# Plain gathers into a freed buffer, added on DVE or POOL, with regrouped scales and a reordered two-expert routing

## What was changed

- `gather` no longer adds and no longer writes X: it lands in `xn[:, tile, 0:D]`, which is free once the scatters have read it. So POOL first waits for the last 16 scatters to land. The result is added to X by an instruction over a whole batch: by DVE in a0 (batches 0, 1) and in a1 (all), by DVE in attention for batches 2 and 3 and by POOL there for batches 4 to 7.
- a0 measures and scales only batches 0 and 1 (`FIRST`). Attention scales batches 2 and 3 after the front of stage 0, and batches 4 to 7 (`LATER` on), which it measures then too, at the end of stage 2. `EARLY` still says which gathers a0 issues.
- In a1 the groups are `GATHERED` (four batches, two, one, one) instead of `NORMS`, and DVE norms one tile of each batch instead of two.
- In b0 and b1 the routing reads the logits in PSUM itself; three steps become one (`pick * NEG + logits`), the memsets of `restart` come first, and the four steps of the gates come after `slot` instead of before the scan.

```diff
-EARLY = 6
+FIRST, LATER, EARLY = 2, 4, 6
+GATHERED = ((0, 4), (4, 6), (6, 7), (7, 8))
...
         def gather(pool, pos, b):
             for tile in range(BT * b, BT * (b + 1)):
-                pool.indirect_dma_start(X[:, tile, :], None, slot_y, bass.IndirectOffsetOnAxis(ap=pos[:, tile:tile + 1], axis=0),
-                                        compute_op=ALU.add).then_inc(gathered(b)[0], 16)
+                pool.indirect_dma_start(xn[:, tile, 0:D], None, slot_y, bass.IndirectOffsetOnAxis(ap=pos[:, tile:tile + 1], axis=0)) \
+                    .then_inc(gathered(b)[0], 16)
+
+        def batch_of(ap, b):
+            return ap[:, BT * b:BT * (b + 1), 0:D]
...
-                front = Front(scope, f"{name}_next", True, wgB, (6, 7), 2) if name == "a1" else None
+                front = Front(scope, f"{name}_next", True, wgB, (6, 7), 1, GATHERED) if name == "a1" else None
...
                         if shared:
-                            own(v.tensor_copy(score[:], logits))
-                            own(v.tensor_reduce(best[:], over_experts(score[:]), AX.X, ALU.max))
-                        else:
-                            own(v.tensor_reduce(best[:], over_experts(logits), AX.X, ALU.max))
+                            own(v.memset(restart[:], 1.0))
+                            own(v.memset(restart[:, :, 0:1], 0.0))
+                        own(v.tensor_reduce(best[:], over_experts(logits), AX.X, ALU.max))
...
-                            first_of_best(pick[:], score[:], best[:])
-                            own(v.tensor_scalar(work[:], pick[:], -1.0, 1.0, ALU.mult, ALU.add))
-                            own(v.tensor_tensor(score[:], score[:], work[:], ALU.mult))
-                            own(v.scalar_tensor_tensor(flat(score[:]), flat(pick[:]), NEG, flat(score[:]), ALU.mult, ALU.add))
+                            first_of_best(pick[:], logits, best[:])
+                            own(v.scalar_tensor_tensor(score[:], pick[:], NEG, logits, ALU.mult, ALU.add))
                             own(v.tensor_reduce(gate[1][:], over_experts(score[:]), AX.X, ALU.max))
                             first_of_best(pick2[:], score[:], gate[1][:])
                             v.tensor_tensor(other[:], gate[1][:], best[:], ALU.subtract).then_inc(centred, 1)
-                            own(v.memset(restart[:], 1.0))
-                            own(v.memset(restart[:, :, 0:1], 0.0))
-                            v.wait_ge(exped, 1)
-                            own(v.tensor_scalar(best[:], other[:], 1.0, None, ALU.add))
...
-                            own(v.tensor_tensor(gate[1][:], gate[0][:], other[:], ALU.mult))
...
                         own(v.tensor_tensor(slot[:], rank[:], sum_from, ALU.add))
+                        if shared:
+                            v.wait_ge(exped, 1)
+                            own(v.tensor_scalar(best[:], other[:], 1.0, None, ALU.add))
...
+                            own(v.tensor_tensor(gate[1][:], gate[0][:], other[:], ALU.mult))
...
                         def measure(b):
                             v.wait_ge(*gathered(b))
+                            own(v.tensor_tensor(batch_of(X, b), batch_of(X, b), batch_of(xn, b), ALU.add))
...
                         if first:
-                            for b in range(EARLY):
+                            for b in range(FIRST):
                                 measure(b)
-                            early = slice(0, BT * EARLY)
+                            early = slice(0, BT * FIRST)
...
                             pool.wait_ge(limits_ready, 1)
+                            for n in range(W - RING, W):
+                                pool.wait_ge(*landing(n))
```

In attention, on ACT, DVE and POOL:

```diff
-                            if j == EARLY:
+                            if j == FIRST:
                                 act.wait_ge(scales_ready, 1)
+                            elif j == LATER:
+                                act.wait_ge(scales_ready, 2)
...
+                        for b in range(FIRST, LATER):
+                            v.wait_ge(*gathered(b))
+                            own(v.tensor_tensor(batch_of(X, b), batch_of(X, b), batch_of(xn, b), ALU.add))
+                            measure(b)
...
-                                if j == EARLY // 2:
-                                    measure_late()
...
+                                if j == 0:
+                                    scale(FIRST, LATER)
+                                elif j == FIRST:
+                                    v.wait_ge(results_added, BATCHES - LATER)
+                                    for b in range(LATER, BATCHES):
+                                        measure(b)
+                                    scale(LATER, BATCHES)
...
                         for b in range(EARLY, BATCHES):
                             gather(pool, pos_a0, b)
+                        for b in range(LATER, BATCHES):
+                            pool.wait_ge(*gathered(b))
+                            pool.tensor_tensor(batch_of(X, b), batch_of(X, b), batch_of(xn, b), ALU.add).then_inc(results_added, 1)
```

More of the change, by code:

```diff
@@ L283, in group @@
             def group(self, g):
-                return slice(BT * NORMS[g][0], BT * NORMS[g][1])
+                return slice(BT * self.groups[g][0], BT * self.groups[g][1])
             def variances(self, v, own, g):
@@ L320, in norm @@
             def norm(self, act, j):
-                act.wait_ge(self.scaled, [j < end for _, end in NORMS].index(True) + 1)
+                act.wait_ge(self.scaled, [j < end for _, end in self.groups].index(True) + 1)
                 for tile in range(BT * j + self.by_dve, BT * (j + 1)):
@@ L349, in measure_behind @@
             def measure_behind(self, v, own, b):
-                for g, (_, end) in enumerate(NORMS):
+                for g, (_, end) in enumerate(self.groups):
                     if b == end - 1:
                         self.variances(v, own, g)
-                for g, (_, end) in enumerate(NORMS):
+                for g, (_, end) in enumerate(self.groups):
                     if b == end or b == end - 1 == BATCHES - 1:
@@ L764, in _ @@
                         if front:
-                            for g, (begin, end) in enumerate(NORMS):
+                            for g, (begin, end) in enumerate(front.groups):
                                 front.seed(act, g)
@@ L1327, in _, with measure, scale @@
                         front_own, back_own = Chain(v, "attn_front"), Chain(v, "attn_back")
-                        def measure_late():
-                            for b in range(EARLY, BATCHES):
-                                v.wait_ge(*gathered(b))
-                                for k in range(BT):
-                                    last = v.bn_stats(one(stats, BT * b + k), one(X, BT * b + k))
-                            own(last)
-                            late = slice(BT * EARLY, TILES)
-                            row_norm(v, own, stats[:, late, :], rstd[:, late], shift[:, late], D, scope, "attn_late", scales_ready)
+                        def measure(b):
+                            for k in range(BT):
+                                last = v.bn_stats(one(stats, BT * b + k), one(X, BT * b + k))
+                            own(last)
+                        def scale(begin, end):
+                            part = slice(BT * begin, BT * end)
+                            row_norm(v, own, stats[:, part, :], rstd[:, part], shift[:, part], D, scope, f"attn_in{begin}", scales_ready)
+                        for b in range(FIRST, LATER):
+                            v.wait_ge(*gathered(b))
+                            own(v.tensor_tensor(batch_of(X, b), batch_of(X, b), batch_of(xn, b), ALU.add))
+                            measure(b)
                         def stage(front, back):
```

14 lines of the change are left out of this document (7 added, 7 removed).

## The program it belongs to

```
x = x + 0.5 * ffn0(layernorm(x))    # 8 experts of width 256, each token goes to one of them   (phase a0)
x = x + attn0(layernorm(x))         # linear attention, 16 heads, a layernorm, a projection     (attention)
x = x + 0.5 * ffn0(layernorm(x))    #                                                           (phase a1)
x = x + 0.5 * ffn1(layernorm(x))    # 8 experts of width 512, two a token, and a shared expert  (phase b0)
x = x + ssm1(layernorm(x))          # a state space layer with a convolution                    (mamba)
x = x + 0.5 * ffn1(layernorm(x))    #                                                           (phase b1)
```

## The kernel as it stood

| | |
|---|---|
| runs | 1265.72, 1265.53, 1261.73 us; median 1265.53 |
| profiled execution | 1267.03 us, its span 1265.2 us |
| busy share of the span | PE 72%, PE weight loads 60%, DVE 53%, ACT 39%, POOL 47% |
| 160 to 180 us (a0 to attention) | PE busy 0.07 us, DVE 6.39, ACT 0.93, POOL 10.77 |
| 442 to 478 us (a1 to b0) | PE busy 17.95 us, DVE 15.20, ACT 10.71, POOL 22.28 |
| granted PE clock, mean | 0.865 |

### One profiled run, no edit

How to read it: one execution, slowest core, us unless ns; L and a number is a source line. 1 busy time by engine, 2 the same in 40 slices (tenths; PEclk the granted TensorE clock), 3 DMA queues, 4 the chain that set the end, 5 groups by cost and what they waited for, 6 DMA issues and landing times. The chain is left out here.

```text
span 1265.2 us, 21934 instructions
## 1 busy us (share of the span) xinstructions
PE 906.1 (72%) x5928; PEld 758.9 (60%) x5929; DVE 668.7 (53%) x2378; ACT 492.5 (39%) x989; POOL 591.5 (47%) x557
## 2 busy tenths in 40 slices
PE   4029926855018849998899185999996789998891
PEld 4016725744006746798789174777764767987891
DVE  6763338875763446044343622777885851343443
ACT  4004524636004624344344044445441754343450
POOL 1027863100027862567775304666770016477754
PEclk9559968979558969999999587999995989999996
DMA  5944620000005620222221500000001002222227
GB/s 176 399 165 117 125 36 9 1 1 1 0 19 127 121 31 16 56 72 79 78 84 51 135 1 0 1 1 0 0 1 67 1 7 64 57 79 76 84 61 208
DMA packets 92490, 82.47 MB, mean 65 GB/s; under 512 B 12960, under 2 KB 84384, under 8 KB 91136
## 3 DMA queue, kind: packets, MB, share of 16 engines
q1 hardware_dynamic: 71936, 52.68, 15.1%
q0 software_dynamic: 20480, 28.91, 8.4%
HBM read 42.30 MB, written 39.25 MB: 64 GB/s over the span
## 5 line engine op out<-in xcount | busy, mean ns | idle before, releaser
L1102 POOL DMA_INDIRECT token_y<-b_y,b_goes_to x142 | 139.7, 984 | 93.5 <-ACT b_y L747 62.4
L656 PE MATMUL bank<-b_bxT,b_bw 128*128 128x128 f32 x1136 | 154.6, 279 | 26.3 <-DVE b_bxT L929 26.2
L656 PEld LDWEIGHTS bank<-b_bxT,b_bw 128*128 128x128 f32 x1136 | 137.8, 192 | 34.7 <-DVE b_bxT L929 34.6
L665 PE MATMUL bank<-w2B,b_hT 128*128 x1136 | 150.6, 276 | 0.0
L1096 POOL DMA_INDIRECT sorted_b<-xn,b_pos x128 | 126.8, 991 | 38.8 <-issue 36.6
L665 PEld LDWEIGHTS bank<-w2B,b_hT 128*128 128x128 f32 x1136 | 138.0, 192 | 0.6
L740 ACT ACTIVATE b_hT<-bank 128x512 f32<-128x512 f32 x142 | 84.8, 597 | 114.2 <-PE bank L656 107.7
L929 DVE COPY b_bxT<-bank 128x128 f32<-128x128 f32 x142 | 40.9, 288 | 139.2 <-PE bank L649 139.2
L1096 POOL DMA_INDIRECT sorted_a<-xn,a_pos x32 | 31.2, 974 | 130.9 <-DVE a_pos L876 121.4
L747 ACT ACTIVATE b_y<-bank,b_gate_in 128x128 f32<-128x128 f32 x142 | 52.1, 367 | 58.7 <-PE bank L665 57.1
L923 DVE COPY b_bw<-w1B 128x512 f32 x142 | 62.8, 445 | 15.6 <-issue 11.2
(11 more groups left out here) (481 smaller groups left out, 2180.6 us busy)
## 6 DMA issues: line engine op xcount, KB each, us to landing
b_rows_in<-sorted_b SPq DMA_DIRECT2D x142, 65.0 KB, 1.9
b_got<-token_y SPq DMA_DIRECT2D x32, 256.0 KB, 5.4
a_rows_in<-sorted_a SPq DMA_DIRECT2D x78, 64.5 KB
slot_y<-a_y SPq DMA_DIRECT2D x78, 64.0 KB, 2.3
sorted_b<-xnT SPq DMA_DIRECT2D x4, 1170.0 KB, 19.6
w1B<-in_b_w SPq DMA_DIRECT2D x2, 2048.0 KB, 16.3
sorted_a<-xnT POOLq DMA_DIRECT2D x4, 645.0 KB, 16.2
slot_y<-xnT SPq DMA_DIRECT2D x3, 832.0 KB, 17.1
```

Source lines behind the costliest of these rows:

```text
L656: last = pe.matmul(bank[2 + q][:, c * P:(c + 1) * P], bw1[k % DEEP][:, c * P:(c + 1) * P], bxT[q][:], start=True, stop=True)
L665: last = pe.matmul(bank[6 + q][:, 0:D], hT[q][:, c * P:(c + 1) * P], w2[:, bass.ds(e, 1), c, :], start=(c == 0), stop=(c == NC - 1))
L1102: pool.indirect_dma_start(token_y, bass.IndirectOffsetOnAxis(ap=goes_to[j % GROUP][:], axis=0), y[j % GROUP][:], None) \
```

## A guess before measuring

TensorE's holes at a0 to attention and a1 to b0 both end with POOL's gathers. Terms -7.9, -10.4 and 0 sum to -18.3 us: 1248.7 against the profiled 1267.03, 1247 as a median; range 1242 to 1257.

## Timing with the edit

The edit saved 1.7% of the run time.

| | before | after |
|---|---|---|
| median, us | 1265.62 | 1242.97 |
| all runs, us | 1261.73 to 1266.10 (4) | 1241.70 to 1244.79 (4) |
| profiled execution / its span, us | 1267.03 / 1265.2 | 1244.79 / 1242.9 |
| mean granted clock | 0.865 | 0.872 |

The ratio after/before is 0.9831 with a 95% interval of 0.9813 to 0.9849: 21.4 us faster, and 22.7 us between the medians; 18.3 were forecast.

The account below looks back on a forecast made before the run.

Parts of the forecast that it names:

- Gather and landing wait: On POOL in a0 and a1: plain gather 0.97 us for 1.54, pitch 1.27; first gather some 1.3 us later.
- Rivals 3 and 4: 3: a0 and a1 gathers wait for stored blocks, 1252.5 us, chance 0.12; 4: plain gather costs 1.25 us, 1256 us, 0.09.
- The start of attention: From a0 to ACT's first attention norm: it comes at 165.4 instead of 179.44, -14.0 us.
- Inside attention: After ACT's first norm (T): POOL's longer run of adds, DVE's new scales and measuring cost +6.1 us.
- The hold: Attention's start: POOL's run of six adds holds a two-input DVE instruction from T + 11.5 to T + 18.1.
- The end of the state instruction: Attention's stage 1: the end of L1355 is passed at T + 24.7 against 19.4, +5.3 us.
- The measuring at stage 2's end: Attention, end of stage 2: DVE measures eight more tiles, +0.6 to +1.6 us, taken +0.8.
- rival 2: POOL yields to DVE between adds in attention: 1245 us, chance 0.16.
- a1 to b0: Second boundary: ACT norms batch 7 at 461.9 instead of 472.76, with one tile more (+0.44): -10.4 us.
- Routing: In b0 and b1: cost and gain 0, as POOL's 15.80 us wait for the first result row covers it.

Follow-up runs that it names:

- regroup_only: The changed kernel with the old accumulating gathers into X, without adds and landing wait; groups, norm share and routing stay: 1256.35 us, 0.9932 of the kernel before.
- pool_gap: The changed kernel with a wait and a small POOL memset after each of POOL's four result adds in attention: 1238.53 us, 0.9796 of the kernel before.
- dve_adds: The changed kernel with results of batches 4 to 7 added by DVE at stage 2's end, not by POOL: 1237.28 us, 0.9785 of the kernel before.
- e_after: The changed kernel timed once more, unaltered, as control beside the other experiments: 1240.99 us, 0.9797 of the kernel before.
- gather_only: The kernel before with plain gathers, DVE's adds and the landing wait, but old groups of scales and old routing: 1242.56 us, 0.9810 of the kernel before.
- no_routing: The changed kernel with the routing part undone: 1240.10 us, 0.9799 of the kernel before.
- spaced: The changed kernel with POOL's attention adds spread: batches 4 and 5 ahead of the last gathers, the others and biases after DVE centres q: 1232.61 us, 0.9746.

## Afterwards

### Why the forecast held, and where its terms were off

**Gather and landing wait.** 0.97 us was taken, 0.95 measured; the pitch is 1.25. The landing wait was put at 1.3 us of delay and is more: the first gather of a1 comes 4.90 us after the last scatter's issue, for 1.35 before, so 3.5. It is hidden, as forecast, since DVE and not POOL is last in both places. Rivals 3 and 4 are out by the same rows: the gather takes 0.95 us and not 1.25, and POOL waits for a release once in a0 (0.20 us at 135.62) and once in a1 (0.21 at 429.93).

**The start of attention.** -14.0 was forecast from DVE's two batches, -13.6 measured. What the forecast did not separate is which half of the change buys it: the groups do nearly all of it alone (`regroup_only`). The plain gather keeps POOL out of the way, done at 161.8 (161.3 forecast); with the old one it passes its last marker at 164.5 and is what ACT's norm follows.

**Inside attention, the term that was mis-sized.** Forecast +6.1, measured +3.6 at stage 3 (T + 42.9 for T + 39.3). The hold was right, L1382 at 6.74 us in the 6 to 7 given and over at T + 18.3 (18.1), and stage 1 came at T + 21.5 (22.5). The end of the state instruction was put 5.3 us late and was 3.8. Then part of it was absorbed: stage 2 starts only 2.2 us later (T + 28.1 for T + 25.9), because before, DVE waited for ScalarE (0.75) and TensorE (0.77) on the way there: from the end of the state instruction to stage 2 it took 6.5 us, and now 4.9. The measuring at stage 2's end cost 1.1, for +0.8. A delay on DVE was summed as if DVE set every stage.

The Trainium skill (SBUF — State Buffer, Who interferes with whom) calls the port pair of DVE and GpSimd an exclusive lock, kept for one whole instruction. With a gap between POOL's adds `pool_gap` agrees: 1.15 us for an instruction of 0.16, one add's worth. Back to back, the measurements decide otherwise: the held instruction gets in only when the whole run is over, be it of two adds (`dve_adds`), of three (`regroup_only`) or of six. That is why rival 2, whose 1245 us is nearest to the result, is still refuted: POOL did not yield between adds.

**a1 to b0.** Forecast 461.9 - 435.87 = 26.0 us from DVE free to the last norm, measured 25.2, so -11.7 where -10.9 was forecast (-10.4 with the added tile). The stretch from there to b0's first matmul, 4.3 us for 5.3, is the granted clock's and not the change's: `e_after`, the same kernel, took 5.7 us at 0.70. This boundary gives more than the first one's net -9.9. Of the 11.7 us the plain gather alone gives 9.6 (`gather_only`, 27.3 for 36.9), the new groups alone 0.3 (`regroup_only`, 36.6).

**Routing.** Forecast 0; `no_routing` shows 0, and POOL's longer idle time is the cover.

**The total, and luck in it.** The two boundaries gave 21.6 us (9.9 and 11.7) where 18.3 was in the sum. That the offset was -19.6 at b0's first matmul, so near the forecast, is luck. Two terms were too small a gain by 3.3 us together; the projection then lost 2.9 us at a lower granted clock, against the 1.0 gained ahead of b0, and no term of the sum held either.

**The rest.** After b0's first matmul come 2.7 us more, where of the change only the routing lies. From b0's first matmul to the last result the fourteen profiled executions take 777 to 784 us without order by kernel: 784.0 before, 781.3 after, 782.8 for the same changed kernel again, 778.1 for `pool_gap`. A piece of it is seen in the granted clock of TensorE. When mamba begins, TensorE had stood still for some 30 us (29.72 before, 29.87 after) and its clock is at the lower level (0.50 is 1.2 GHz). The window in which it comes back differs, first before, then after:

```profile
720.00:730.00 10.00, 6.22 (x22) 5.32 (x23) 7.25 (x30) 2.48 (x3) 0.00 (x0) 0.50 0.01 2
730.00:740.00 10.00, 9.95 (x45) 8.66 (x44) 2.94 (x10) 3.17 (x6) 0.00 (x0) 0.69 0.00 0
```

```profile
700.00:710.00 10.00, 6.71 (x24) 5.71 (x25) 6.83 (x28) 2.48 (x3) 0.00 (x0) 0.50 0.00 0
710.00:720.00 10.00, 9.90 (x62) 8.80 (x61) 4.12 (x15) 4.73 (x9) 0.00 (x0) 0.98 0.00 0
```

TensorE issues 62 matmuls instead of 45 in the same ten busy microseconds, and the offset goes from -20.5 us at mamba's first matmul to -23.0 some 13 us later. What decides on which side an execution falls was not tried.

### What to carry to other kernels

When a change has two parts that both remove one wait, time each alone: here either took most of the wait away, and the second added little at that place. Place the helping engine's two-input adds where the other engine runs reductions, reciprocals and statistics. Placing them so gave 6.5 us here (`spaced`), while breaking the run into single adds beside other work gave nothing that the times show (`pool_gap`). Count a delay stage by stage, and let it shrink where the delayed engine was waiting before.

### What the runs showed of the hardware that was not expected

A two-input DVE instruction of 0.69 us that meets a run of GpSimd's two-input adds ends 0.55 to 0.57 us after the run: run of two 2.45 us (`dve_adds`), of three 5.08 (`regroup_only`), of six 6.74. The smaller L1355 of the earlier trace rows, 0.29 us elsewhere, ends 0.16 us after it, so what follows the run is about the instruction's own work. A `TENSOR_SCALAR` with one input tile was held as well (L200 in `pool_gap`, 1.03 us for 0.17), while a reduction, a reciprocal and the statistics beside such adds kept their 0.69, 0.14 and 0.87 us (`spaced`). DVE's own add beside a plain gather can also cost GpSimd something: issues of 1.19 and 1.32 us, for 0.95, at 159.01 and 160.50 beside DVE's L975. It does not always: in a1, with six such adds beside POOL's gathers, only the issue at 434.04 is long (1.31 us).

The attention's projection, the same code in each, takes 28.7 us in `e_after` and 25.8 in `pool_gap`. First the one, then the other:

```profile
260.60:289.30 28.70, 20.48 (x128) 18.64 (x127) 22.50 (x98) 16.24 (x35) 0.00 (x0) 0.80 0.00 1
```

```profile
259.80:285.60 25.80, 15.77 (x124) 13.82 (x123) 22.49 (x98) 16.28 (x35) 0.00 (x0) 1.00 0.01 1
```

The granted clock is 0.80 and 1.00, TensorE is busy 20.5 and 15.8 us, and the other engines do the same work. In windows of 5 us `e_after` has it at 1.00 between 265 and 270 and at 0.57 between 275 and 280, where `pool_gap` stays at 1.00. Up to stage 7 of attention the two kernels are level (236.98 both), so 3 us of their later distance are this. What tips the clock one way or the other was not tried. The changed kernel's runs lie 9 us apart (1237.4 to 1246.1), which is why the stages are compared here and not the spans.
